# Degrees from one-hot planes, and a gate product split into an old state and its change

## What was changed

- Degrees are no longer column sums of `AT`. For each group of 4 destinations and each of 128 edge slots the early stage writes which destination owns the edge (`owner`); four one-hot planes of it, summed over the partitions by 20 products in all, give the degrees.
- The recurrence keeps an fp16 copy of the state of every step. From round 1 on, TensorE adds, ahead of time, the products of the previous round's copy with both halves of the weights; on the chain it multiplies only the fp16 difference between the new state and that copy with the fp16 weights. VectorE makes the difference with a scan. Round 1 no longer has cheap steps.
- Gate inputs are stored as two fp16 parts, a value and a rest, and preloaded by six fp16 identity products in place of three fp32 ones. VectorE writes the rests, between the normalized tiles.
- The weights and the scan's sign are negated, so the state is stored negated where that matters, and the last addition is a subtraction.

```diff
-            steps(1, 0, COARSE, False)
-            steps(1, COARSE, L, True)
+            steps(1, 0, L, True)
...
-                for s in range(NT):
-                    ins = nc.tensor.matmul(degree_bank(c)[:, 0:w], ones_h[:, :], AT[:, s, c0:c0 + w],
-                                           start=(s == 0), stop=(s == NT - 1))
+                n = w // G
+                for d in range(G):
+                    ins = nc.tensor.matmul(degree_bank(c)[:, d * n:(d + 1) * n], ones_h[:, :],
+                                           owner_hot[d][:, c0 // G:c0 // G + n], start=True, stop=True)
...
-                for c in range(NC - 1):
-                    if n == -(-(CHUNKS[c][0] + CW) // (UG * G)) + 3:
-                        pe.wait_ge(S["counts_stored"], n - 3)
-                        degrees(c)
...
+            dve.wait_ge(S["counts_done"], NU - SU)
+            for d in range(G):
+                nc.vector.tensor_scalar(owner_hot[d], owner[:, 0:NG], float(d + 1), None, ALU.is_equal) \
+                    .then_inc(S["owner_hot"], 1)
...
+            def gate_rests(s):
+
+                for b in range(3 * KH):
+                    n = s * 3 * KH + b
+                    dve.wait_ge(S["g_stored"], n + 1)
+                    nc.vector.scalar_tensor_tensor(
+                        out=gate_columns(s, b, 1), in0=ps[n % 4][:, 0:TW].rearrange("p (c t) -> p c t", c=TC),
+                        scalar=gcol[:, b // KH, b % KH:b % KH + 1], in1=gate_columns(s, b, 0),
+                        op0=ALU.add, op1=ALU.subtract).then_inc(S["g_rest"], 1)
...
+            gate_input_order(normalized, gate_rests)
...
-                        nc.vector.tensor_tensor(h_hi[:, new], go, tc, ALU.mult) \
-                            .then_inc(S["hhi_done"], 1)
-                        nc.vector.tensor_tensor(h_new, kc(go), kc(tc), ALU.mult) \
-                            .then_inc(S["h_f32"], 1)
-                        dve.wait_ge(S["h_f32"], n + (u + 1))
-                        nc.vector.tensor_tensor(kc(h_lo[:, new]), h_new, kc(h_hi[:, new]), ALU.subtract) \
-                            .then_inc(S["hlo_done"], 1)
+                        if full:
+                            m = (r - 1) * L + j * UN
+                            nc.vector.tensor_scalar(old_h, kept, -1.0, None, ALU.mult).then_inc(S["old_set"], 1)
+                            dve.wait_ge(S["old_set"], m + (u + 1))
+                            dve.wait_ge(S["tc_done"], n + (u + 1))
+                            nc.vector.tensor_tensor_scan(news[:, new], factors_h.rearrange("p n o -> p (n o)"),
+                                                         terms_h.rearrange("p n o -> p (n o)"),
+                                                         0.0, ALU.mult, ALU.add).then_inc(S["new_done"], 1)
+                        else:
+                            dve.wait_ge(S["tc_done"], n + (u + 1))
+                            nc.vector.tensor_tensor(chunks(new_h[new], 1), go, tc, ALU.mult) \
+                                .then_inc(S["new_done"], 1)
+                        nc.vector.tensor_tensor(h_out, go, tc, ALU.mult).then_inc(S["h_f32"], 1)
+                        if full:
+                            dve.wait_ge(S["preloaded"], m + (u + 1))
+                        nc.vector.tensor_tensor(kept, go, tc, ALU.mult).then_inc(S["h_kept"], 1)
...
             def preload(u, t):
 
-                row = xg[:, ds(t, 1), :].rearrange("p t n -> p (t n)")
                 for g in range(3):
-                    nc.tensor.matmul(ps[2 * g + u % 2][:, 0:GW], ident[:, :], row[:, g * GW:(g + 1) * GW],
-                                     start=True, stop=False, skip_group_check=True)
+                    for q in range(2):
+                        part = xg[:, q, g * KH:(g + 1) * KH, :, ds(t, 1)].rearrange("p b c t -> p b (c t)")
+                        nc.tensor.matmul(ps[2 * g + u % 2][:, 0:GW].rearrange("p (b c) -> p b c", b=KH),
+                                         ident_h[:, :], part,
+                                         start=q == 0, stop=False, skip_group_check=True)
+
+            def preload_old(u, t):
+
+                for b in range(3 * KH):
+                    bank, o = ps[b // KH * 2 + u % 2], b % KH * CH
+                    for k in range(KH):
+                        for w in (Vhi, Vlo):
+                            ins = nc.tensor.matmul(bank[:, o:o + CH], w[:, k, col(b)],
+                                                   before_h[:, k, :, ds(t, 1)].rearrange("p c t -> p (c t)"),
+                                                   start=False, stop=False, skip_group_check=True)
+                ins.then_inc(S["preloaded"], 1)
+
+            def step(r, j, u, full, shift=0, wrap=False):
+
+                n = r * L + j * UN - SKIP
+                t = j * UN + (u + 1)
+
+                def add(b):
+                    bank, o = ps[b // KH * 2 + u % 2], b % KH * CH
+                    for k in range(KH):
+                        ins = nc.tensor.matmul(bank[:, o:o + CH], Vhi[:, k, col(b)],
+                                               chunks(new_h[u % 2], 1, shift)[:, k], start=False,
+                                               stop=k == KH - 1, skip_group_check=True)
+                    return ins
+
+                pe.wait_ge(S["new_done"], n + (u + 1))
+                add(2)
+                add(3).then_inc(S["cg_done"], 1)
+                add(0)
+                add(1).then_inc(S["ci_done"], 1)
+                pe.wait_ge(S["h_kept"], n + (u + 1))
+                add(4)
+                add(5).then_inc(S["co_done"], 1)
+                preload(u + 1, t)
+                if full:
+                    preload_old(u + 1, 0 if wrap else t)
```

More of the change, by code:

```diff
@@ L106, in graph_layer_kernel @@
         ident = sb("ident", [P, P], F32)
+        ident_h = sb("ident_h", [P, P], FP16)
         ones_h = sb("ones_h", [P, P], FP16)
@@ L174, in graph_layer_kernel @@
         onehot_a = build(2 * BG * P // 2).bitcast(FP16).rearrange("p (b g n) -> p b g n", b=2, g=BG)
+        owner_hot = [onehot_a[:, 1].rearrange("p g n -> p (g n)")[:, d * NG:(d + 1) * NG] for d in range(3)] \
+            + [onehot_u[:, 1].rearrange("p g n -> p (g n)")[:, 0:NG]]
         iota_u = sb("iota_u", [P, US], FP16)
@@ L189, in graph_layer_kernel @@
         sraw, draw, f_i, f_j = (early(EB * P).bitcast(I32).rearrange("p (b e) -> p b e", b=EB) for _ in range(4))
+        place = sraw.rearrange("p b e -> p (b e)")[:, 0:NGP]
+        owner = group
         edge_g = early(EB * P // 2).bitcast(FP16).rearrange("p (b e) -> p b e", b=EB)
@@ L197, in graph_layer_kernel @@
         wd32 = Wd[:, :, :, :].rearrange("p a k n -> p (a k n)")
-        xg = at32[:, 0:(L + 1) * 3 * GW].rearrange("p (t n) -> p t n", t=L + 1)
         o1 = (L + 1) * 3 * GW
+        xg = at32[:, 0:o1].bitcast(FP16).rearrange("p (q b c t) -> p q b c t", q=2, b=3 * KH, c=CH)
         hist = at32[:, o1:o1 + KH * (CH * L + 1)].rearrange("p (k n) -> p k n", k=KH)
         assert o1 + KH * (CH * L + 1) <= NT * ND // 2
+        before = hist[:, :, 0:CH * L].rearrange("p k (c t) -> p k c t", t=L)
+        behind = hist[:, :, 1:CH * L + 1].rearrange("p k (c t) -> p k c t", t=L)
         Ucat = Wcat[:, :, :, :].rearrange("p a k n -> p (a k n)")[:, 0:KH * 3 * D] \
@@ L219, in graph_layer_kernel, with chunks @@
         h0 = st[:, 14 * GW:15 * GW]
-        tc = st[:, 5 * GW:6 * GW]
-        go = st[:, 6 * GW:7 * GW]
         diff = st[:, 9 * GW:11 * GW].rearrange("p (b k c) -> p b k c", b=2, k=KH)
         moved = st[:, 11 * GW:11 * GW + 2]
-        h_hi = st[:, 12 * GW:13 * GW].bitcast(FP16).rearrange("p (b n) -> p b n", b=2)
-        h_lo = st[:, 13 * GW:14 * GW].bitcast(FP16).rearrange("p (b n) -> p b n", b=2)
+        S2 = 2 * KH * (CH + 1)
+        o2 = 23 * GW + 2 * S2
+        factors_h = st[:, 23 * GW:23 * GW + S2].rearrange("p (n o) -> p n o", o=2)
+        terms_h = st[:, 23 * GW + S2:o2].rearrange("p (n o) -> p n o", o=2)
+        news = st[:, o2:o2 + S2].bitcast(FP16).rearrange("p (b n) -> p b n", b=2)
+        def chunks(ap, o, shift=0):
+            return ap.rearrange("p (k c) o -> p k c o", k=KH)[:, :, 1 - shift:CH + 1 - shift, o]
+        tc, go, old_h = chunks(factors_h, 1), chunks(terms_h, 0), chunks(terms_h, 1)
+        new_h = [news[:, b].rearrange("p (n o) -> p n o", o=2) for b in range(2)]
+        hist_h = st[:, o2 + S2:o2 + S2 + KH * (CH * L + 1) // 2].bitcast(FP16).rearrange("p (k n) -> p k n", k=KH)
+        before_h = hist_h[:, :, 0:CH * L].rearrange("p k (c t) -> p k c t", t=L)
+        behind_h = hist_h[:, :, 1:CH * L + 1].rearrange("p k (c t) -> p k c t", t=L)
         names = """x_last_loaded wmix_loaded mixvec_loaded edges_loaded bias_loaded
@@ L233, in graph_layer_kernel @@
         att_done att_copied att_bn att_stats att_std att_rstd att_n att_added bf_added
-        raw_set dve_step first_ready less_done starts_sum start_lo start_ready row_hot edge_fields fields_done
```

(153 more changed lines are left out.)

22 lines of the change are left out of this document (3 added, 19 removed).

## What the kernel has to compute

```python
def _edge_conv(x, src, dst, W, b):          # three layers of it
    m = jnp.concatenate([x[dst], x[src] - x[dst]], axis=-1) @ W + b
    s = jax.ops.segment_sum(m, dst, num_segments=N)
    cnt = jax.ops.segment_sum(jnp.ones((dst.shape[0],), m.dtype), dst, num_segments=N)
    return s / jnp.maximum(cnt, 1.0)[:, None]     # cnt: the degrees
...
def step(carry, xs):                        # N = 2500 steps, H = 256, batch 1
    h, c = carry
    xi_t, xf_t, xg_t, xo_t = xs
    i_t = jax.nn.sigmoid(xi_t + h @ V_i)
    g_t = jnp.tanh(xg_t + h @ V_c)
    o_t = jax.nn.sigmoid(xo_t + h @ V_o)
    c_new = h * c + i_t * g_t               # the f gate is not used
    h_new = o_t * jnp.tanh(c_new)
    return ((h_new, c_new), h_new)
...
xn = _layernorm(x)
x = x + gnn(xn, edge_index) + attention(xn)
x = x + recurrence(_layernorm(x))
```

## The kernel as it stood

| what | value |
|---|---|
| median of three runs | 1459.99 us (1459.68 to 1460.98) |
| the profiled execution, its own time | 1459.74 us |
| its span in the profile | 1458.0 us |
| TensorE matmul busy | 1336.3 us, 92% |
| VectorE busy | 784.1 us, 54% |
| ScalarE busy | 452.5 us, 31% |
| mean granted TensorE clock | 0.766 |
| one-hot stage, 205.9 to 299.3 us: TensorE, VectorE busy | 66.76 us, 71.26 us |
| gate inputs, 714.3 to 775.8 us: TensorE, ScalarE busy | 57.97 us, 43.59 us |

### Its profile

One profiled execution on the slowest core, in us unless ns is written; L12 is line 12 of the kernel. 1 busy time (PEld: TensorE's weight loads), 2 busy tenths in 40 slices (PEclk: granted clock), 3 DMA queues, 4 the chain that ended last, 5 costly groups with the idle time before them and its releaser, 6 DMA issues.

```text
span 1458.0 us, 35315 instructions
## 1 busy us (share of the span) xinstructions
PE 1336.3 (92%) x13183; PEld 991.9 (68%) x13183; DVE 784.1 (54%) x2399; ACT 452.5 (31%) x1661; POOL 23.8 (2%) x40
## 2 busy tenths in 40 slices
PE   4878877789999999999899999999999999999996
PEld 2456444544444444444568999999999999999995
DVE  5577796754342324122534666666555555555555
ACT  2233344410020002000275444444333333333331
POOL 1040000000000000000000000000000000000000
PEclk9989986689999999999997555555556666556665
DMA  6000000000000000000100000000000000000002
GB/s 187 1 1 1 1 15 1 1 1 0 0 8 8 0 0 0 0 0 0 44 1 0 0 0 0 1 0 0 1 2 0 0 0 0 1 0 0 0 0 72
DMA packets 14739, 12.72 MB, mean 9 GB/s; under 512 B 2168, under 2 KB 14428, under 8 KB 14684
## 3 DMA queue, kind: packets, MB, share of 16 engines
q1 hardware_dynamic: 14684, 11.99, 2.7%
HBM read 9.43 MB, written 2.56 MB: 8 GB/s over the span
## 4 chain that ended last, share of the span: by engine, by line
PE 71%; DVE 19%; ACT 6%; issue 4%; DMA 0%; DVEq 0%; ACTq 0%
PE bank L1337 18%; PE bank L1281 18%; PE bank L1349 13%; PE bank L1095 8%; DVE rz L885 4%; PE bank L1325 4%; DVE Yp L1023 4%; PE bank L1301 3%; PE bank L1211 2%; ACT Yp L591 2%; ACT Yp L582 2%; DVE AT L1031 1%; PE bank L1180 1%; DVE Yp L1029 1%; DVE Yp L1034 1%
## 5 line engine op out<-in xcount | busy, mean ns | idle before, releaser
L1337 PE MATMUL bank<-AT,ident 128*128 (+1 forms) x1878 | 441.3, 401 | 1.2 <-DVE AT L1003 1.2
L1337 PEld LDWEIGHTS bank<-AT,ident 128*128 128x128 f32 x1878 | 391.5, 303 | 1.7 <-DVE AT L1003 1.7
L1349 PE MATMUL bank<-Yp,rz 128*128 128x32 f16 x5952 | 295.8, 189 | 23.0 <-DVE Yp L1029 17.2
L1349 PEld LDWEIGHTS bank<-Yp,rz 128*128 128x128 f16 x5952 | 280.4, 107 | 39.4 <-DVE Yp L1029 25.2
L1281 PE MATMUL bank<-AT,Yp 128*128 (+2 forms) x1200 | 257.5, 376 | 2.4 <-DVE Yp L844 2.4
L1281 PEld LDWEIGHTS bank<-AT,Yp 128*128 (+1 forms) x1200 | 117.3, 98 | 144.1 <-issue 9.7
L1023 DVE TENSOR_TENSOR_SCAN Yp<-Yp 128x128 f32<-128x128 f32 x312 | 132.5, 425 | 141.8 <-ACT Yp L585 132.2
L1349 PE MATMUL bank<-Yp,Wd 128*128 128x32 f16 x2208 | 175.6, 186 | 0.0
L582 ACT ACTIVATE Yp<-bank 128x64 f32<-128x64 f32 x312 | 71.7, 230 | 315.6 <-PE bank L1349 315.6
L1349 PEld LDWEIGHTS bank<-Yp,Wd 128*128 128x128 f16 x2208 | 150.6, 106 | 0.0
L1095 PE MATMUL bank<-Wcat,hT 128*128 128x512 f32 (+1 forms) x320 | 125.0, 546 | 3.9 <-DVE X L852 3.9
(11 more groups left out here) (186 smaller groups left out, 1100.9 us busy)
## 6 DMA issues: line engine op xcount, KB each, us to landing
out<-X SPq DMA_DIRECT2D x4, 512.0 KB
X<-in_x SPq DMA_DIRECT2D x3, 640.0 KB, 6.0
Wcat<-in_L_gnn_Wf SPq DMA_DIRECT2D x4, 256.0 KB, 4.3
AT<-in_L_mix_Wqkv SPq DMA_DIRECT2D x1, 768.0 KB, 8.6
Wcat<-in_L_gnn_W SPq DMA_DIRECT2D x3, 256.0 KB, 5.1
Wd<-in_L_gnn_W SPq DMA_DIRECT2D x3, 256.0 KB, 5.7
AT<-in_src SPq DMA_DIRECT2D x1, 640.0 KB
AT<-in_dst SPq DMA_DIRECT2D x1, 640.0 KB
```

The source lines that it names most:

```text
L1337: nc.tensor.matmul(ps[2 * g + u % 2][:, 0:GW], ident[:, :], row[:, g * GW:(g + 1) * GW], start=True, stop=False, skip_group_check=True)
L1349: ins = nc.tensor.matmul(bank[:, o:o + CH], w[:, k, col(b)], h[:, u % 2, k * CH:(k + 1) * CH], start=False, stop=last and k == KH - 1, ski ...
```

## On the chip

Run time went up by 14.3%.

The changed kernel takes 1669.76 us (median of four runs, 1666.68 to 1670.59) against 1460.49 us beside it: ratio 1.143, 95% interval 1.141 to 1.145. It is 209 us slower; 1385 us were forecast.

The account below looks back on a forecast made before the run. The recurrence was taken to be bound by its chain TensorE, ScalarE, VectorE, TensorE, over 312 steps. Recurrence 65 us less, degrees 22 us less, gate inputs 12 us more: 1460 - 65 - 22 + 12 = 1385 us, range 1350 to 1425 us.

Parts of the forecast that it names:

- move into the time in which TensorE waited: In the full recurrence steps: 24 products sent before the input gate is ready leave the chain, filling TensorE's idle time.
- A full time step: In the recurrence: a step with all products, 2.29 us before, forecast at 1.95 us with the scan, 240 of them.
- to fit beside ScalarE's work: In the recurrence: VectorE's two more small operations were taken to fit during ScalarE's work; no time was added.
- The chain itself: In the recurrence: TensorE, ScalarE, VectorE, TensorE, repeated over 312 steps; 72 x 1.75 + 240 x 1.95 = 594 us against 659.
- The new scan on the chain: In the recurrence: a scan of 0.42 us replaces the 0.23 us product that gave the new state, 0.19 us more.
- A cheap step: In the recurrence: a step that sends 8 products before its input gate, 1.86 us before, forecast 1.75 us without TensorE's limit.
- The identity products: In each recurrence step: six fp16 ones near 0.35 us replace fp32 ones of 1.52 us, so TensorE stops being a second limit.
- The degrees: In the one-hot stage: twenty short products replace a hundred, end near 283 us, not 307.1; 22 us less after 2 us extra.
- The gate inputs: In the gate-input stage: TensorE waits for VectorE's rests before its next transposes; 12 us more, an estimate.
- a further round: In the recurrence: the differently rounded state misses the tolerance, adding 156 us, to 1541 us; slower had chance 0.05.

## Looking back

### Why the prediction was wrong

It forecast 1385 us, 75 us faster; the kernel became 209 us slower. One term, which the forecast left out of its sum, made most of that.

**The main cause: the products moved off the chain read their operand at a step of 160 bytes, and so take 1.56 us a time step, not 0.65 us.** The prediction said that the 24 products with the old state "move into the time in which TensorE waited", and gave them no price at all. At 0.027 us each, the pace of such products in the kernel before, they would have been 0.65 us, and with them TensorE's work in a time step, 0.32 us on the chain + 0.35 + 0.65 = 1.32 us, an estimate, would have fitted into 1.95 us. They came every 0.065 us. A full time step took 3.10 us instead of the forecast 1.95 us; 240 x 1.15 = 276 us, nearly all of the 285 us between forecast and result. With those reads made adjacent (of values that are not the right ones) and all work and waits kept, the kernel took 1471.25 us in place of 1669.76 us: 198.5 of the 285 us. The clock is not the cause: it was granted at 1.2 GHz in the full time steps of both. What is left is the ring and the identity products, below. With the kept state laid out by time step, which makes reads and writes adjacent and computes all that the changed kernel does, it took 1434.21 us. The Trainium skill, page "SBUF — State Buffer", section "Door 1: The DMA port swizzle", says that accesses within one 16-byte line run at full rate if a line is hit at least twice, and that each move to a new line costs. By that rule a distance of 8 bytes is free and one of 16 bytes is not. A run in which these products read elements 8, 16 and 32 bytes apart nearly agrees: 0.033 us a product at 8 bytes, a little over the 0.027 us of adjacent ones, and 0.060 us at 16 and 32. The same note calls 8 bf16 elements free, and there this case differs: 8 fp16 elements are 16 bytes, and cost 0.060 us against 0.027 us.

**A ring was overlooked.** The forecast took VectorE's two additional small operations "to fit beside ScalarE's work". One of them, the write of the kept state (the fp16 copy of the state that the next round reads), is tied to TensorE at both ends: it waits for the products that read what it overwrites, and the last products of the next step wait for it because it reads the output gate. While the products are long, this ring ends last: 0.44 us of write, with its hand-overs, adds to TensorE's time. With a second buffer for gate and tanh, the products unchanged, the time step fell to 2.61 us and the kernel to 1554.95 us. With the layout by time step and the second buffer together it took 1418.36 us, at 2.02 us a time step.

**The chain itself was summed nearly right.** The new scan on the chain, in place of a product of 0.23 us, was priced at the 0.42 us of another scan; it takes 0.43 us, and the chain of scan, tanh, scan and products measures 2.02 us where it ends last, against 1.95 us forecast. A cheap step was put at 1.75 us; two in a row of the changed kernel start 1.75 us apart (850.95 and 852.70 us), and 1.80 us is the mean with the ends of the round. But the chain was only one of two candidates for what ends last, and TensorE's side had been measured only for the work that it did before.

**The identity products were underpriced.** 0.35 us was the estimate for six fp16 ones. They take 0.73 us: the elements of their operand are 162 bytes apart and the column comes from the loop counter, and either alone costs about that. With adjacent elements the loads still spanned 0.74 us in the loop, and 0.34 us only where the column is fixed; with the column fixed and 162 bytes the six took 0.73 us. This did not decide the sign: the fp32 ones in their place had taken 1.36 to 1.52 us, and with layout and second buffer together they are hidden.

**The degrees went as forecast, nearly.** The one-hot stage became 25.8 us shorter and the stages ahead of it 7.1 us longer, a gain of 18.7 us, against 22 us. The plane writes run through in 73.07 us for 70, as 1.04 us each had said. The new VectorE work of the early stage takes some 2.8 us; the start of the layer products moved by 7.1 us. Another 2.8 us are 66 products on the chain that took 11.96 us (from 62.00 us, mean granted clock 0.76) where they had taken 9.14 us (from 61.50 us, clock 1.00). The rest was not traced to a cause.

**The gate inputs cost 15.5 us, against 12 us.** The chain shows, between two groups of 24 products, a ScalarE write of 0.54 us, a VectorE write of the second fp16 part (the rest) of 0.55 us, and then normalized tiles and transposes, which before had run ahead. The stages ahead of the recurrence together became 2.3 us shorter; the forecast had them 10 us shorter.

The way to slower that was named, a further round, did not occur: 312 steps ran in both.

### What to carry to other kernels

Work taken off a chain into another engine's idle time must be priced with the operands that it will read there, not with the shape alone; and a buffer kept in the order of the data (here by stretch) should be laid out so that what one instruction reads lies side by side. For work so moved, follow its result as well: whoever overwrites what it reads waits for it, and if the next step waits for that write, the idle time has become part of a ring, which a second buffer can open.

### What the runs showed of the hardware

- TensorE, fp16, 32 moving columns, clock granted at 1.2 GHz: one product every 0.027 us with adjacent elements or elements 4 bytes apart (the new products on the chain, whose operand is a scan's every second result: 12 in 0.32 to 0.33 us), 0.033 us at 8 bytes, 0.060 us at 16 and 32 bytes, 0.065 us at 160 bytes.
- VectorE: a product of 128x64 written as fp16 takes 0.43 us when the elements are 160 bytes apart and 0.23 to 0.24 us when they are adjacent; the same product written as fp32 320 bytes apart took 0.25 us. The fp16 write over a long distance is the dear one.
- With the moving operand's address from a loop counter six products were loaded more slowly. With 64 adjacent columns (two pieces of 32) their loads lay within 0.34 us with fixed addresses and 0.74 us in the loop, with a register operation of 46 ns for nearly each; that these operations are the reason was not tested.
